# Attention keys without zero padding, and score matmuls on 64-row tiles of TensorE

**Profile.** One profiled execution on the slowest core, in us unless ns is written; L12 is line 12 of the kernel. 1 busy time (PEld: TensorE's weight loads), 2 busy tenths in 40 slices (PEclk: granted clock), 3 DMA queues, 4 the chain that ended last, 5 costly groups with the idle time before them and its releaser, 6 DMA issues.

```text
span 326.5 us, 6552 instructions; the slowest of 8 cores (321.3 to 326.5 us)
## 1 busy us (share of the span) xinstructions
PE 265.1 (81%) x2494; PEld 163.7 (50%) x2510; DVE 242.7 (74%) x571; ACT 164.9 (51%) x293; POOL 67.9 (21%) x89
## 2 busy tenths in 40 slices
PE   1197689398858787656866899999999989999994
PEld 1074456285546544323411554444445444989994
DVE  3887988987996767898898877777778743446754
ACT  4146566238827654221310476767767768484320
POOL 9800708707614848000000000000000000000000
PEclk9999769959977978976565799999999999999999
DMA  4684000010003542102157500000000000000000
GB/s 92 170 211 92 0 14 3 2 12 3 3 0 66 120 118 56 30 24 69 48 126 219 220 3 0 2 3 0 2 0 2 2 0 3 0 2 0 19 0 16
DMA packets 26959, 14.31 MB, mean 44 GB/s; under 512 B 13648, under 2 KB 25552, under 8 KB 26544
## 3 DMA queue, kind: packets, MB, share of 16 engines
q1 hardware_dynamic: 26928, 13.89, 16.5%
HBM read 11.07 MB, written 3.60 MB: 45 GB/s over the span
## 4 chain that ended last, share of the span: by engine, by line
PE 62%; DVE 23%; issue 6%; ACT 4%; DMA 3%; SPq 1%; another core or an unknown queue 0%; DVEq 0%; ACTq 0%
PE bank L1356 10%; PE bank L1342 8%; PE bank L1369 8%; PE bank L1295 8%; DVE row_max L1500 7%; PE bank L1384 4%; PE bank L935 3%; PE bank L951 2%; DVE xn L673 2%; PE bank L925 2%; DVE conv L747 2%; DMA k<-k_stack 2%; PE bank L1044 2%; PE bank L999 1%; PE bank L1012 1%
## 5 line engine op out<-in xcount | busy, mean ns | idle before, releaser
L1500 DVE TENSOR_REDUCE row_max<-bank 128x1 f32<-128x512 f32 (+1 forms) x128 | 84.3, 687 | 20.8 <-PE bank L1295 17.2
L1452 ACT ACTIVATE seg_mix<-bank 128x1024 f32<-128x1024 f32 x64 | 65.5, 1024 | 43.6 <-PE bank L1342 43.0
L1295 PE MATMUL bank<-k,q 128*128 128x512 bf16 (+1 forms) x144 | 50.5, 404 | 14.4 <-DVE row_max L1500 10.5
L1295 PEld LDWEIGHTS bank<-k,q 128*128 128x128 bf16 x160 | 14.8, 105 | 53.4 <-DVE row_max L1500 43.8
L1356 PE MATMUL bank<-seg_mix,v 128*32 128x256 f32 x512 | 40.7, 391 | 0.6 <-issue 0.2
L1342 PE MATMUL bank<-q,k 128*128 128x256 bf16 x256 | 38.9, 275 | 1.4 <-issue 0.8
L1342 PEld LDWEIGHTS bank<-q,k 128*128 128x128 bf16 x256 | 24.5, 99 | 10.2 <-issue 2.5
L747 DVE SCALAR_TENSOR_TENSOR conv<-pre,conv_w,conv 128x256 f32<-128x256 f32 x48 | 24.4, 562 | 0.0
L1579 DVE TENSOR_TENSOR seg_rhs<-seg_rhs,bank 128x512 f32<-128x512 f32 x16 | 11.0, 687 | 17.9 <-ACT seg_rhs L1437 17.4
L608 POOL TENSOR_TENSOR x_pad<-rows,dt 32x256 f32<-32x256 f32 x32 | 21.8, 680 | 2.0
L1437 ACT ACTIVATE seg_rhs<-bank 128x512 f32<-128x512 f32 x16 | 9.6, 597 | 22.5 <-PE bank L1369 22.4
(11 more groups left out here) (201 smaller groups left out, 459.5 us busy)
## 6 DMA issues: line engine op xcount, KB each, us to landing
k<-k_stack SPq DMA_DIRECT2D x8, 256.0 KB, 5.1
q<-q_stack SPq DMA_DIRECT2D x4, 256.0 KB, 3.7
x_pad<-in_w_T SPq DMA_DIRECT2D x1, 1024.0 KB, 8.8
xc<-in_w_T SPq DMA_DIRECT2D x1, 1024.0 KB, 10.8
x_to<-in_w_T SPq DMA_DIRECT2D x1, 1024.0 KB, 13.2
seg_rhs<-in_neg_delta SPq DMA_DIRECT2D x4, 192.0 KB
k_stack<-qk_part SPq DMA_DIRECT2D x4, 192.0 KB, 2.3
x_all<-in_u_own SPq DMA_DIRECT2D x1, 512.0 KB, 5.4
```

Of the source, the lines that this page charges most:

```text
L1295: last = MM(to[:, i * (end - begin):(i + 1) * (end - begin)], q[:, pair, queries(of, slice(t * P, (t + 1) * P))], k[:, pair, odd, begin:en ...
L1452: A(probs[:, n % RING, :, :].rearrange("p h s -> p (h s)"), bank[:, 2 * (n % 2):2 * (n % 2) + 2, :].rearrange("p k s -> p (k s)"), ACT.Exp ...
L1500: V.tensor_reduce(row_max[:, of, r, t * HEADS + heads.start:t * HEADS + heads.stop], frm.rearrange("p (h s) -> p h s", h=len(heads)), AXX, ...
```

**Starting point.**

| | before |
|---|---|
| time, median of 3 runs | 328.95 us (328.62 to 330.62) |
| span of the profiled execution (slowest core) | 326.5 us |
| TensorE matmuls busy | 265.1 us (81%) |
| VectorE busy | 242.7 us (74%) |
| ScalarE busy | 164.9 us (51%) |
| GpSimd busy | 67.9 us (21%) |
| chain of work that ended last: TensorE, VectorE, DMA | 62%, 23%, 3% |
| granted TensorE clock, 190 to 326 us | 1.00 |
| granted TensorE clock, 140 to 170 us | 0.67 |

**Computes.**

```python
q = (x @ wq.T).reshape(B, S, num_heads, D)      # B 4, S 1024, num_heads 16, D 8
k = (x @ wk.T).reshape(B, S, num_heads, D)
v = (x @ wv.T).reshape(B, S, num_heads, D)
scores = jnp.einsum('bqhd,bkhd->bhqk', q, k) * scale
probs = jax.nn.softmax(scores, axis=-1)
out = jnp.einsum('bhqk,bkhd->bqhd', probs, v).reshape(B, S, H)
```

**Patch.**

`k` is stored once, with the even head in partitions 0 to 63 and the odd head in 64 to 127. Every score matmul, of strips and of `scores(n)`, takes 64 partitions of `q` and `k`. In `scores(n)` the even heads write one bank and the odd heads the other. A strip of two heads now holds two heads of the same parity. The zero fill of `k` on GpSimd and its wait are gone, and a load of `k` is one DMA for 128 partitions and not two for 64.

```diff
-    k_pairs = scratch["k"].rearrange("(u i) d c s -> i (d c) u s", i=2)
+    k_pairs = scratch["k"].rearrange("(u i) d c s -> (i d c) u s", i=2)
...
-                sp.wait_ge(keys_zeroed, 1)
             sp.dma_start(keep["q"][:, :, of_q], q_pairs[:, :, of_q]).then_inc(qk_loaded[v], 16)
-            for odd in range(2):
-                sp.dma_start(keep["k"][64 * odd:64 * odd + 64, :, odd, of_k],
-                             k_pairs[odd, :, :, of_k]).then_inc(qk_loaded[v], 16)
+            sp.dma_start(keep["k"][:, :, of_k], k_pairs[:, :, of_k]).then_inc(qk_loaded[v], 16)
...
-        POOL.memset(keep["k"][:].bitcast(F32), 0.0).then_inc(keys_zeroed, 1)
...
-    STRIPS = [[(r, t, range(h, h + 2 * PAIR // (end - begin))) for r, (begin, end) in enumerate(ranges)
-               for t in range(QT) for h in range(0, HEADS, 2 * PAIR // (end - begin))] for ranges in KEY_RANGES]
+    STRIPS = [[(r, t, range(h, h + 1) if end - begin == 2 * PAIR else range(h, HEADS, 2))
+               for r, (begin, end) in enumerate(ranges)
+               for t in range(QT) for h in range(HEADS if end - begin == 2 * PAIR else 2)]
+              for ranges in KEY_RANGES]
...
+    def half_rows(odd):
+        return slice(odd * P // 2, (odd + 1) * P // 2)
+    def slot_of(h):
+        return h % 2 * HEADS // 2 + h // 2
...
                 last = MM(to[:, i * (end - begin):(i + 1) * (end - begin)],
-                          q[:, pair, queries(of, slice(t * P, (t + 1) * P))], k[:, pair, odd, begin:end],
-                          start=True, stop=True)
+                          q[half_rows(odd), pair, queries(of, slice(t * P, (t + 1) * P))],
+                          k[half_rows(odd), pair, begin:end], start=True, stop=True)
...
-                last = MM(bank[:, 2 * (n % 2) + h // 2, h % 2 * COLS:(h % 2 + 1) * COLS],
-                          k[:, pair, odd, kt * P:(kt + 1) * P], q[:, pair, queries(u)], start=True, stop=True)
+                last = MM(bank[:, 2 * (n % 2) + odd, h // 2 * COLS:(h // 2 + 1) * COLS],
+                          k[half_rows(odd), pair, kt * P:(kt + 1) * P], q[half_rows(odd), pair, queries(u)],
+                          start=True, stop=True)
...
-                          probs[:, n % RING, h, :], start=(kt == 0), stop=(kt == KT - 1))
+                          probs[:, n % RING, slot_of(h), :], start=(kt == 0), stop=(kt == KT - 1))
...
-            "k": sb("k", [P, AH // 2, 2, L], BF16),
+            "k": sb("k", [P, AH // 2, L], BF16),
```

More of the change, by code:

```diff
@@ L299, in state_space_and_qkv @@
     qk_stored = sem("qk_stored")
-    keys_zeroed = sem("keys_zeroed")
     qk_loaded = [sem(f"qk_loaded{v}") for v in range(NS)]
@@ L1250, in heads_of @@
         return [(h, (u % QUADS * HEADS + h) // 2, h % 2) for h in range(HEADS)]
+    def half_rows(odd):
+        return slice(odd * P // 2, (odd + 1) * P // 2)
+    def slot_of(h):
+        return h % 2 * HEADS // 2 + h // 2
     def queries(u, of=slice(0, COLS)):
         return slice(half_of(u) * COLS + of.start, half_of(u) * COLS + of.stop)
-    QK_LOADED = 16 * 3
+    QK_LOADED = 16 * 2
     small_loads = [(wo[:], w["wo_T"]), (rms2_col[:], w["ln2_col"]), (router[:], w["gate_w_T"]),
@@ L1499, in read @@
             ranges = KEY_RANGES[half_of(of)]
-            V.tensor_reduce(row_max[:, of, r, t * HEADS + heads.start:t * HEADS + heads.stop],
+            V.tensor_reduce(row_max[:, of, r, t * HEADS + heads.start:t * HEADS + heads.stop:heads.step],
                             frm.rearrange("p (h s) -> p h s", h=len(heads)), AXX, ALU.max).then_inc(strip_read, 1)
```

**Outcome.** Run time went down by 2.4%.

The changed kernel took 320.66 us (median of 4 runs, 319.89 to 323.27) beside 328.80 us for the kernel before (4 runs). The ratio is 0.9756 with a 95% interval of 0.9724 to 0.9787. It is faster by 8.1 us, or 2.4%.

A forecast was written before the change was run, and what follows sets the result against it. The prediction took TensorE to set the 1.47 us attention step, since ScalarE idles until the score matmuls end. Its sum was 329 - 13.4 + 4, about 319 us, with a range of 311 to 328 us.

The forecast's parts named there:

- The size of a step: 64 attention steps: four score matmuls take two slots, not four; 0.21 us less each, from 1.47 to 1.26 us.
- What was taken back: 64 attention steps: TensorE waits more often for the strip reader, 687 ns a strip; 4 us off the gain.
- estimated 13.4 us: 64 attention steps: whole saving from score matmuls running side by side, before the 4 us taken off.
- Two terms that were set to nothing: Zero fill and loads of k: off the path, counted as nothing; the early strips' cost also stayed outside the sum.
- way to the other side: 48 early strips pay 0.1 us each, pairs don't overlap: 334 us; chance 0.08 for slower by over 1%.

**Why the prediction was right, and what it missed.**

**The main cause.** The forecast was 319 us and the time 320.66 us. The gain comes from the 64 attention steps, which TensorE paces: matmuls over 64 partitions run side by side on the two halves of its rows, above all the score matmuls of an even and an odd head. With all scores of the steps put on the same half, and nothing else changed, the steps took 92.9 us against 84.1 us with the halves used in parallel; that kernel took 329.59 us, ratio 1.004 to the kernel before. Its steps took as long as those of the kernel before (92.8 us), but not for the same reasons. Without the first eight intervals between exponentials the steps took 80.8 us before, 77.6 us with all scores on one half and 71.1 us after the change. So 6.4 of the 9.7 us are the pairs of scores. The other 3.3 us came with the rest of the change: strips, the score matmuls that VectorE reads for the row maximum, also run beside scores and strips of the other half. The first eight intervals took 12.0, 15.4 and 13.0 us.

**The size of a step was right.** The prediction took 0.21 us off each step by letting the four score matmuls of a step take the time of two. Its terms add up to 319.6 us, which it wrote as about 319 us. A step with one strip went from 1.33 to 1.11 us, and one without strips from 1.11 to about 0.90 us. The Trainium skill, TensorEngine Tiling (Array Packing), Key Properties, states that tiles work independently and in parallel; the traces agree, with four scores in 0.39 us and not 0.61 us.

**A condition that it didn't see.** The prediction charged the gain to the scores alone. With the scores alone on 64 rows the steps took 90.5 us, and with the strips alone 100.0 us, ratio 1.029 to the kernel before. Each added change of tile shape in a step costs about 0.1 us: strip to scores 0.32 us where both had one shape 0.23 us, and steps of 1.43 and 1.75 us where there had been 1.33 and 1.54 us. Moving both kinds at once keeps the number of changes as it was. The same section of the Trainium skill says that changing the tiling mode drains TensorE; the traces agree, at about 0.1 us a time. Beyond that, strips on 64 rows run beside scores and other strips: a step with two of them went from 1.54 to 1.17 us, more than the prediction's 0.21 us.

**What was taken back: the amount nearly right, the reason less than half.** The prediction took 4 us off the gain because TensorE would wait for VectorE, which reads the strips. Of the estimated 13.4 us the steps kept 8.7 us, so 4.7 us went: about 2.7 us in the first eight intervals, which grew by 1.0 us instead of shrinking by 1.7 us, and 1.8 us in the others. That the two together come near 4 us is luck. The part behind the first eight intervals is the reader's, less what strips running beside other matmuls gave: in the chain of work that ended last, between 195 and 260 us, its share went from 6.2% to 16.5% (4.0 to 10.7 us of 65), and the interval in which a new group of heads waits for its maxima grew from 2.06 to 2.71 us. The part at the start was not foreseen and goes with the clock. Before, TensorE was granted full speed 1.0 us after the first exponential (mean of the cores), after the change 7.8 us after it, so the first steps ran at 1.2 GHz and not at 2.4 GHz. Windows on the slowest core from 8 us before the first exponential, before and then after (columns: window, its length, then busy time and instructions of PE, PEld, DVE, ACT and POOL, then the granted clock, the DMA share and GB/s):

```profile
174.90:182.90 8.00, 5.68 (x26) 2.49 (x25) 6.88 (x16) 0.00 (x0) 0.00 (x0) 0.50 0.94 325
182.90:186.90 4.00, 3.31 (x32) 2.13 (x31) 3.51 (x11) 3.07 (x3) 0.00 (x0) 0.95 0.34 139
186.90:190.90 4.00, 3.85 (x46) 2.00 (x43) 3.61 (x10) 2.31 (x3) 0.00 (x0) 1.00 0.00 0
```

```profile
176.10:184.10 8.00, 5.37 (x28) 1.91 (x24) 6.60 (x15) 0.00 (x0) 0.00 (x0) 0.50 0.89 351
184.10:188.10 4.00, 2.92 (x19) 1.50 (x18) 3.15 (x10) 2.24 (x3) 0.00 (x0) 0.50 0.23 90
188.10:192.10 4.00, 4.00 (x31) 1.29 (x30) 2.64 (x9) 1.86 (x2) 0.00 (x0) 0.50 0.00 0
192.10:196.10 4.00, 4.00 (x53) 1.71 (x55) 3.10 (x6) 3.15 (x4) 0.00 (x0) 0.98 0.00 0
```

TensorE is busy for all of the window from 188.1 to 192.1 us and gets through 31 matmuls, where 53 follow in the next 4 us. The first four intervals took 8.0 us and not 5.8 us (means of the cores). Which part of the change holds the clock back is not settled. With strips ahead of the steps on 128 rows full speed still came 7.4 us after the first exponential; with the scores alone on 64 rows it came after 4.8 us, with the strips alone after 3.9 us, and with all scores on one half after 11.3 us.

**Two terms that were set to nothing.** The zero fill was called off the path. In the kernel before, two VectorE scalings that need 0.60 us ended only with the 7.08 us fill on GpSimd, at 14.8 us, and the state-space block's first GpSimd product came at 32.7 us (mean of the cores), after the change at 30.5 us. The fill's part is shown: the four kernels with the single fill, whatever else they had, gave that product at 32.1 to 32.7 us and started their first strip at 127.8 us on average; the three without a fill gave 29.2 to 30.5 us and 126.8 us. With the fill put back in two halves it was 30.2 us, and the time did not move. The page before had the held scaling on the chain of work that ended last (`DVE xn L673 2%`). About 1 us thus reaches the first strip; how much reaches the end was not measured by itself. Against it stands the early stage, +2.4 us. The prediction had this as its way to the other side, 5 us for strips between full-array matmuls at a guessed 0.1 us for two changes of tile shape, and put nothing of it into the sum. With those strips back on 128 rows the early stage took 51.3 us (51.8 before, 54.2 after), so half of that price is real; in the steps each single change costs about 0.1 us. The loss of 2.4 us and the gain of 1.5 us ahead of the first strip nearly cancel, and that the sum held in spite of both is luck.

**What to carry to other kernels.**

Two matmuls that contract over half of TensorE's rows can run side by side if they take different halves, and zero padding to 128 rows gives that away. Here they also wrote different banks; one bank for both was not tried. Move all the work that stands between them to the same tile shape in one go: here each part alone gave -1.0% and +2.9%, and both together -2.4%. Where such matmuls are sparse among full-array work they gain nothing and cost: look at whether another engine sets the pace there, and at what the granted clock does, before changing them too.

**What the runs showed of the hardware.**

- The order in which the program issues matmuls of the two halves made no difference: even, even, odd, odd took 84.2 us in the steps, and even, odd, even, odd 84.1 us, with four matmuls in 0.40 and 0.39 us.
- A matmul over 64 rows took as long as one over 128 (283 and 275 ns for 256 columns): fewer rows pay only through what runs beside them.
- With 64-row strips in the early stage (the changed kernel) the granted clock from 130 to 155 us was 0.53, and with 128-row strips (the kernel before) 0.72, though TensorE was busy slightly longer (36.1 and 34.8 us from 130 to 180 us on the slowest core). Which property of the strips does it is open.
- A long GpSimd fill held a VectorE instruction to its end: 7.61 us for two scalings that take 0.60 us by themselves, and 3.99 us when the fill was cut in two.
- Matmuls of one half did not have to match in kind to run beside those of the other: with all scores on one half, a strip of the other half started 10 ns before them, and the step stayed at 1.11 to 1.12 us.
